# Return loads in one go, thinner scatters, and three stores behind four loads

## The edit

It has four parts. The return loads of the second group get a buffer each: twelve tiles go into the area of the result buffers `ys` (named `yb`), the last into a buffer of `yg`; all 26 DMAs are issued in a row, once every result is stored, and are waited for in four batches of three or four tiles. The two results of a token lie side by side in `y_rows`, 2 KB in a piece. The output of the second group is stored from ScalarE's queue, two DMAs for each tile. The scatters of the first group run one in a turn, and two in each third turn. The stores of results 28 to 30, the first group's last, stand behind the loads of units 31 to 34, the second group's first.

```diff
--- before.py
+++ after.py
@@ -213,6 +213,8 @@
         take = carve(HsA_area.rearrange("p t a d -> p (t a d)").bitcast(fp32))
         ys = take(128, YS, D)
         to = take(128, YS, dt=i32)
+
+        yb = HsA_area.rearrange("p t a d -> p (t a d)").bitcast(fp32)[0:P, 0:YS * D].rearrange("p (t k d) -> p t k d", k=2, d=D)
 
         spare = carve(tTt.rearrange("p a k n -> p (a k n)"))(128, UNITS[1])
 
@@ -354,7 +356,7 @@
         u_ld, u_st = sems("u_ld", XS), sems("u_st", -(-UNITS[0] // YB) + -(-UNITS[1] // YB))
         u_T, u_xT, u_w, u_m1, u_g, u_m2, u_y = (sem("u_T"), sem("u_xT"), sem("u_w"), sem("u_m1"), sem("u_g"), sem("u_m2"),
                                                 sem("u_y"))
-        y_ld, y_back, y_acc, x_out = sems("y_ld", YG), sems("y_back", YG), sem("y_acc"), sem("x_out")
+        y_ld, y_back, y_acc, x_out = sems("y_ld", YG), sems("y_back", 4), sem("y_acc"), sem("x_out")
         q_go, q_mlp, q_moe = sem("q_go"), sem("q_mlp"), sem("q_moe")
         q_w, q_z, q_tab, q_iota, q_idx, q_oh, q_mm, q_add = (sem("q_w"), sem("q_z"), sem("q_tab"), sem("q_iota"), sem("q_idx"),
                                                              sem("q_oh"), sem("q_mm"), sem("q_add"))
@@ -448,6 +450,14 @@
             g = unit_group[q]
             nth = (q - unit_base[g]) // YB
             return u_st[nth + (-(-UNITS[0] // YB) if g else 0)], 16 * min(YB, UNITS[g] - nth * YB)
+
+        def both_results(t):
+            at = t - GROUPS[1][0]
+            return yb[:, at, :, :] if at < YS // 2 else yg[:, at - YS // 2, :, :]
+
+
+        BACK = [GROUPS[1][0] + GROUPS[1][1] * k // 4 for k in range(5)]
+        back_of = {t: k for k in range(4) for t in range(BACK[k], BACK[k + 1])}
 
         def group_end(t):
             g = group_of[t]
@@ -613,37 +623,38 @@
                 sp.wait_ge(u_y, q + 1)
                 sp.dma_start(ys_dram[q * 128:(q + 1) * 128, :], ys[:, q % YS, :]).then_inc(st_block(q)[0], 16)
 
-            y_rows = y_dram[0:2 * P * GROUPS[1][1], :].rearrange("(k n) d -> n k d", k=2)
+            y_rows = y_dram[0:2 * P * GROUPS[1][1], :].rearrange("(n k) d -> n (k d)", k=2)
 
             def load_results(t):
-
                 at = (t - GROUPS[1][0]) * P
-                if t == GROUPS[1][0]:
-                    for q in range(unit_base[1], NUNIT, YB):
-                        sp.wait_ge(*st_block(q))
-                sp.wait_ge(y_acc, t - YG + 1)
                 for r in (slice(0, WIDE), slice(WIDE, P)):
-                    sp.dma_start(yg[r, t % YG, :, :], y_rows[at + r.start:at + r.stop, :, :]).then_inc(y_back[t % YG], 16)
-
-            def store_out(t):
+                    sp.dma_start(both_results(t)[r, :, :].rearrange("p k d -> p (k d)"),
+                                 y_rows[at + r.start:at + r.stop, :]).then_inc(y_back[back_of[t]], 16)
+
+
+
+            def stores_behind(q):
+                if q == unit_base[1] - 1:
+                    return range(q - 4, q - 2)
+                if q == unit_base[1] + 3:
+                    return range(unit_base[1] - 3, unit_base[1])
+                return [q - 4] if 4 <= q < unit_base[1] else []
+
+            for q in range(NUNIT):
+                load_unit(q)
+                for a in stores_behind(q):
+                    store_unit(a)
+            for t in range(GROUPS[0][1]):
                 sp.wait_ge(y_acc, t + 1)
                 sp.dma_start(out[tile_cols(t), :], x_all[:, t, :]).then_inc(x_out, 16)
-
-            for q in range(NUNIT):
-                load_unit(q)
-                if 0 <= q - 4 < UNITS[0]:
-                    store_unit(q - 4)
-            for t in range(GROUPS[0][1]):
-                store_out(t)
+            for g in range(2):
+                for q in range(unit_base[g], unit_base[g] + UNITS[g], YB):
+                    sp.wait_ge(*st_block(q))
             for t in range(GROUPS[1][0], NT):
                 load_results(t)
-                if t - GROUPS[1][0] >= YG - 1:
-                    store_out(t - YG + 1)
-            for t in range(NT - YG + 1, NT):
-                store_out(t)
             sp.wait_ge(g_bad, 1)
             slow = sp.value_load(bad[0:1, 0:1], min_val=0, max_val=1)
-            sp.wait_ge(x_out, 16 * NT)
+            sp.wait_ge(x_out, 16 * (GROUPS[0][1] + 2 * GROUPS[1][1]))
 
 
             with sp.If(slow):
@@ -1621,11 +1632,12 @@
                 if t < GROUPS[1][0]:
                     dve.wait_ge(y_ld[t % YG], 32 * (t // YG + 1))
                 else:
-                    dve.wait_ge(y_back[t % YG], 32 * ((t - GROUPS[1][0]) // YG + 1))
+                    dve.wait_ge(y_back[back_of[t]], 32 * (BACK[back_of[t] + 1] - BACK[back_of[t]]))
                 dve.wait_ge(t_acc, t + 1)
                 acc = x_all[:, t, :]
-                step(v.scalar_tensor_tensor(acc, yg[:, t % YG, 0, :], wts[:, 0, t:t + 1], acc, ALU.mult, ALU.add))
-                v.scalar_tensor_tensor(acc, yg[:, t % YG, 1, :], wts[:, 1, t:t + 1], acc, ALU.mult, ALU.add).then_inc(y_acc, 1)
+                y2 = yg[:, t % YG, :, :] if t < GROUPS[1][0] else both_results(t)
+                step(v.scalar_tensor_tensor(acc, y2[:, 0, :], wts[:, 0, t:t + 1], acc, ALU.mult, ALU.add))
+                v.scalar_tensor_tensor(acc, y2[:, 1, :], wts[:, 1, t:t + 1], acc, ALU.mult, ALU.add).then_inc(y_acc, 1)
 
             def combine_beside(q):
 
@@ -1982,6 +1994,12 @@
                     if 0 <= q - 14 < NT:
                         tok_acc(q - 14)
 
+
+            for t in range(GROUPS[1][0], NT):
+                act.wait_ge(y_acc, t + 1)
+                for r in (slice(0, WIDE), slice(WIDE, P)):
+                    act.dma_start(out[t * P + r.start:t * P + r.stop, :], x_all[r, t, :]).then_inc(x_out, 16)
+
             act.wait_ge(g_bad, 1)
             slow = act.value_load(bad[0:1, 0:1], min_val=0, max_val=1)
             with act.If(slow):
@@ -2124,7 +2142,7 @@
                 pool.wait_ge(g_bad, 1)
 
                 first, n = GROUPS[1]
-                g.iota(hrow[:, first:first + n, D:D + 1], pattern=[[P, n], [0, 1]], base=0, channel_multiplier=1,
+                g.iota(hrow[:, first:first + n, D:D + 1], pattern=[[2 * P, n], [0, 1]], base=0, channel_multiplier=2,
                        allow_small_or_imprecise_dtypes=True)
                 g.memset(euler[:, :], math.e)
                 g.iota(iota_q[:, :], pattern=[[1, QM]], base=0, channel_multiplier=0, allow_small_or_imprecise_dtypes=True)
@@ -2151,7 +2169,7 @@
 
             def second_rows(first, n):
                 ids = tok[:, first:first + n, D:D + 1]
-                mark(g.tensor_scalar(ids, ids, float(P * GROUPS[1][1]), None, ALU.add))
+                mark(g.tensor_scalar(ids, ids, 1.0, None, ALU.add))
 
 
             def gather(t):
@@ -2196,7 +2214,7 @@
                     hb(1, t)
                 if 0 <= turn - AT[2] - 4 < NT:
                     hb(2, turn - AT[2] - 4)
-                some_scatters(2, turn)
+                some_scatters(2 if turn % 3 == 0 else 1, turn)
                 if turn == AT[2]:
                     token_constants()
                 if turn == first_end + 6:
```

## The computation

```python
xn = layernorm(x)
h = xn
for l in range(3):                                   # graph layers, 9375 edges
    z = (1 + eps[l]) * h + segment_sum(h[src], dst)
    h = relu(layernorm(relu(z @ W1[l] + b1[l]) @ W2[l] + b2[l] + h))
x = x + h + mixer(xn)                                # attention over channels, then an MLP
tokens = layernorm(x)                                # 3125 x 256
p = softmax(tokens @ router_w.T)                     # 8 experts, the best 2 of each token
out = x + tokens + sum over the 2 experts of weight * (gelu(tokens @ w1[e] + b1[e]) @ w2[e] + b2[e])
```

## The kernel as it stood

| what | value |
|---|---|
| time, median of 3 | 1149.8 us (1143.27 to 1152.92) |
| profiled execution: time, span | 1142.72 us, 1141.0 us |
| TensorE busy | 1005.1 us, 88% |
| VectorE busy | 681.3 us, 60% |
| ScalarE busy | 375.3 us, 33% |
| GpSimd busy | 455.4 us, 40% |
| DMA moved | 66.62 MB, mean 58 GB/s |

### Its profile

How to read it: one execution, slowest core, us unless ns; L and a number is a source line. 1 busy time by engine, 2 the same in 40 slices (tenths; PEclk the granted TensorE clock), 3 DMA queues, 4 the chain that set the end, 5 groups by cost and what they waited for, 6 DMA issues and landing times.

```text
span 1141.0 us, 20689 instructions
## 1 busy us (share of the span) xinstructions
PE 1005.1 (88%) x7153; PEld 764.0 (67%) x7153; DVE 681.3 (60%) x1664; ACT 375.3 (33%) x1102; POOL 455.4 (40%) x635
## 2 busy tenths in 40 slices
PE   7999999789999999997898999999988988898840
PEld 5688987567888888854465467556655667787730
DVE  7565356778999999422476234237754575456634
ACT  3332322344555555512132022102211132564410
POOL 7275554200243443324243123123337524728770
PEclk9899999899999999999999899999998998999985
DMA  8300120004330000000500000310003203654455
GB/s 208 133 12 1 12 58 17 23 2 172 104 47 1 2 2 1 2 1 1 143 1 1 1 1 1 122 60 1 1 3 97 72 10 90 177 146 139 131 163 176
DMA packets 77070, 66.62 MB, mean 58 GB/s; under 512 B 28665, under 2 KB 73093, under 8 KB 76882
## 3 DMA queue, kind: packets, MB, share of 16 engines
q1 hardware_dynamic: 65906, 51.34, 15.8%
q0 software_dynamic: 11056, 13.90, 4.6%
HBM read 40.72 MB, written 32.81 MB: 64 GB/s over the span
## 4 chain that ended last, share of the span: by engine, by line
PE 57%; DVE 14%; POOL 10%; issue 7%; ACT 5%; DMA 4%; SPq 2%; DVEq 0%; POOLq 0%; ACTq 0%
PE bank L919 18%; PE bank L811 5%; PE bank L824 5%; PE bank L1026 4%; PE bank L952 4%; PE bank L1037 4%; PE bank L895 4%; PE bank L938 3%; POOL xs_rows L2149 2%; DMA arena<-xs_rows 2%; DVE arena L1402 2%; PE bank L788 2%; POOL work L2108 2%; DMA arena<-y_rows 2%; POOL small L2025 1%
## 5 line engine op out<-in xcount | busy, mean ns | idle before, releaser
L895 PE MATMUL bank<-arena,HsA 125*128 125x250 fp8e4 (+1 forms) x1200 | 160.5, 274 | 0.0
L919 PE MATMUL bank<-arena,tokens 125*128 125x500 fp8e4 (+2 forms) x700 | 143.8, 357 | 0.0
L919 PE MATMUL bank<-arena,HsA 125*128 125x500 fp8e4 (+2 forms) x700 | 143.0, 356 | 0.0
L2024 POOL TENSOR_SCALAR small<-small 125x1 f32<-125x1 f32 x75 | 26.8, 358 | 260.3 <-DVE small L1445 189.8
L1878 ACT ACTIVATE arena<-bank 125x500 fp8e4<-125x500 f32 (+1 forms) x175 | 95.2, 551 | 82.7 <-PE bank L876 81.4
L895 PEld LDWEIGHTS bank<-arena,HsA 125*128 125x128 f16 x1200 | 109.8, 97 | 15.2
L919 PEld LDWEIGHTS bank<-arena,tokens 125*128 125x128 f16 x700 | 68.2, 98 | 62.2 <-issue 4.2
L1402 DVE TENSOR_TENSOR arena<-arena 128x1024 f16<-128x1024 f16 x150 | 107.8, 735 | 2.0 <-PE bank L876 1.6
L919 PEld LDWEIGHTS bank<-arena,HsA 125*128 125x128 f16 x700 | 68.5, 100 | 59.5 <-issue 2.3
L1439 DVE TENSOR_TENSOR work<-bank,rows_area 125x256 f32<-125x256 f32 x75 | 31.7, 423 | 113.2 <-PE bank L952 112.3
L2099 POOL TENSOR_TENSOR small<-small 125x1 f32<-125x1 f32 x50 | 29.0, 580 | 151.2 <-DVE small L1448 151.0
(11 more groups left out here) (266 smaller groups left out, 1847.6 us busy)
## 6 DMA issues: line engine op xcount, KB each, us to landing
xs_rows<-in_x SPq DMA_DIRECT2D x2, 3125.0 KB
arena<-xs_rows SPq DMA_DIRECT2D x33, 128.5 KB, 2.7
arena<-in_L_ffn_w SPq DMA_DIRECT2D x16, 256.0 KB, 3.9
arena<-xs_rows SPq DMA_DIRECT2D x31, 128.0 KB, 3.6
ys_rows<-HsA SPq DMA_DIRECT2D x31, 128.0 KB
h_rows<-rows_area SPq DMA_DIRECT2D x5, 625.0 KB
acc_rows<-tokens SPq DMA_DIRECT2D x5, 625.0 KB
tokens<-acc_rows SPq DMA_DIRECT2D x5, 625.0 KB
```

The costliest lines, as they stand in the source:

```text
L895: ins = mm(bank[4 + f][:, 0:w * P], lhsT=HsA[:, i, part, f * 128:(f + 1) * 128], rhs=table(at, w, i), start=(i == 0 and part == 0), stop=( ...
L919: ins = mm(bank[b][:, 0:w * P], lhsT=hs_of(l)[:, i, part, f * 128:(f + 1) * 128], rhs=table(at, w, i), start=(i == 0 and part == 0), stop= ...
```

## A guess before measuring

The prediction took return loads to pace the tail and GpSimd to pace layer 3's routing twice. Gains of 7 us (tail) and 1.5 us (border) less 1 us (routing) made 7.5 us, so 1142 us, range 1131 to 1151.

## Measured

The kernel now needs 0.82% less time.

The change took 1138.22 us (median of 8 runs, 1134.17 to 1143.12) where the kernel before, timed beside it, took 1146.78 us (8 runs, 1141.74 to 1152.92): ratio 0.9918, 95% interval 0.9894 to 0.9942. The ratios here are those on record and not the quotients of two medians (1138.22/1146.78 is 0.9925); a gain is 8.6 us by these medians and 9.4 us by the ratio. The profiled execution took 1136.81 us with a span of 1135.1 us, 5.9 us shorter than the span before.

The account below looks back on a forecast made before the run.

Parts of the forecast that it names:

- the end of the kernel: After the last result write: without the four-buffer loop the span ends at 1133 to 1135, 6 to 8 us less.
- The steps inside the end: Return loads to span end: 26 issues end near 1121, landing 3 to 5 us later, sums 4 us, store 4.4 us.
- The routing stretch: Routing of layer 3, paced by GpSimd: stalls partly hidden, first unit later, nearly equal; net cost 1 us.
- the thinner scatters: Routing of layer 3: 24 scatters over 18 turns instead of 12 hide 0 to 8 us of GpSimd's stalls.
- the late first unit: After the last two scatters: first unit ready about 934, while TensorE wanted it at 927.05; cost 7 us.
- The border of the groups: Second group's third load, issued only at 1016.93 behind a waiting store: issued earlier it gives back 1 to 2 us.
- its largest term: Tail after the last result write, counted as 7 us gained in the sum.
- The two other terms: Border between the groups, 1.5 us gained, and routing of layer 3, 1 us lost.
- The other side: Routing stalls stay, first unit costs 7 us plus lower clock, tail gives only 4 us: 1153 us; slower by over 1%: 0.09.

## Afterwards

### Why the prediction was right in sum, and wrong in two of its terms

The forecast was 1142 us, 7.5 us less than the 1149.8 us known then. Measured were 1138.22 us, inside the range of 1131 to 1151, at a ratio of 0.9918, or 0.0082 x 1146.78 = 9.4 us less (8.6 us by the medians). Of the 3.8 us between 1142 and 1138.22, 3.0 come from the time of the kernel before, 1146.78 us in the runs beside the change. The interval of the ratio lies on both sides of a gain of 1%, for which the forecast had 0.37 and for less of it 0.54.

**The main cause is the end of the kernel, and it was forecast rightly.** After the last result is written nothing runs but loads, sums and stores. Before, the loads went round a loop of four buffers: a pair of loads could leave only when the tile four places earlier had been summed, behind the store of that tile in SyncE's queue, and the sums waited for the loads, 8.8 us together. It took 29.6 us from the first of these loads to the end, with the DMA engines 61 to 69% busy in the middle of it. With a buffer for every tile, the loads in one row and the stores on ScalarE's queue it took 22.9 us, with the engines 94 and 98% busy in the middle, and one such wait of 1.59 us. The forecast was 6 to 8 us; the two profiles show 6.7 us, and the new end alone, without the other parts, took 1140.26 us against 1147.07 us, ratio 0.9934 (0.991 to 0.9957), 6.8 us by the medians and 7.6 us by the ratio. The Trainium skill, "DMA: Bandwidth & Descriptors", section "Anatomy of one DMA — SWDGE (gpsimd) path", which is on DMAs issued by GpSimd, states that DMA engines do not wait on semaphores and that any such wait happens on the issuing sequencer before dispatch. By that rule what waits is the issuing queue and not the DMA engines. The trace agrees: SyncE stood 0.65 us between a pair of loads and the next store, and the DMA engines had a third of their time free. Which is worth more, the buffers or the second queue, no run separates; the program argues for the buffers, as each load waited for the same sum as the store ahead of it.

**The steps inside the end.** 26 issues of 0.37 us were forecast to end near 1121; they ended at 1122.2, from a start 0.75 us later. The last landing was forecast 3 to 5 us behind that; it came at 1127.56, 5.3 us behind the end of the last issue. A load that took 2.72 us to land at the start of the old end took 5.69 us here; this fits the full DMA engines, which the forecast had not priced. The last sums took 3.7 us and the last stores 1135.1 - 1131.3 = 3.8 us, where 4 and 4.4 were forecast.

**The routing stretch was mis-sized.** The step was: the thinner scatters hide 0 to 8 us of GpSimd's stalls, the late first unit costs 7 us, the two are nearly equal, net cost 1 us. The runs show a net gain: with the thin scatters alone the kernel took 1143.22 us against 1147.07 us, ratio 0.996 (0.9946 to 0.9975), 3.9 us by the medians and 4.6 us by the ratio. The term that was too small is the first, put at about 6 us: it measured 9.8 us. From the first routing step on GpSimd to the square root of a tile's normalisation that stands ahead of the last two scatters the same 442 matmuls took 69.42 us where they had taken 79.20. Of these 9.8 us, 5.9 are idle time of TensorE (10.3 to 4.4 us) and 3.9 its busy time (68.9 to 65.0 us), as its granted clock rose from 0.94 to 1.00 of 2.4 GHz on the mean. The three executions with thin scatters took 69.42 us each for this stretch, the five with dense ones 78.9 to 80.9 us.

The forecast had priced GpSimd's stalls alone, and they fell by only 3.7 us, from 4.71 and 2.60 us to 2.18 and 1.45 us. Two things it had put at nothing. With two scatters in a turn GpSimd set the pace by the scatters themselves, which had 32.7% of the chain of waits in this stretch and 5.5% after. And the gaps that GpSimd made in TensorE's work cost more than their length: behind 3.80 us of idling four matmuls took 2.07 us that took 1.03 later.

The cost was nearly as forecast: of the 9.8 us only 3.8 were left when the first unit was transposed, so 6.0 us went to the late scatters and their landing, with a wait of TensorE of 4.50 us. From the square root to the second routing step the granted clock is 0.80 where it was 0.93.

**The border of the groups had the wrong sign.** The step was: the second group's third load (unit 33) goes out late, at 1016.93, and the chain of waits runs 3.15 us through it, so loads issued earlier give 1 to 2 us back. But TensorE's own row at the landing says that it had idled 0.30 us before it. The 3.15 us were the DMA's duration, most of it beside work. And the new order puts one more store, that of the result 27, ahead of the first load of the second group; TensorE then waited 3.03 us for the first unit of that group, which had come without a wait. Moved alone, this order took 1148.11 us against 1147.07 us, ratio 1.0015 (0.9994 to 1.0037), which excludes the forecast gain. GpSimd's first gather came 12.7 and 14.4 us behind the store of result 26 in the two kernels with the new order, and 10.6 to 11.8 us behind it in the six with the old one. What that costs in time stays open: the change with only this part taken back took 1135.84 us, ratio 0.9906 against the 0.9918 of the whole, and the intervals overlap.

So the sum came near because its largest term was right. The two other terms had errors of opposite sign, a net gain of 4.6 us for a cost of 1 and a likely cost of 1 to 2 us for a gain of 1.5, and that they in part cancel is luck. The three parts timed alone give 0.9934 x 0.996 x 1.0015 = 0.9909, which agrees with the 0.9918 of all three.

**The other side** was forecast at 1153 us, if the stalls stayed and the first unit cost all its 7 us. The two stalls fell from 7.3 to 3.6 us together; a wait and a low clock at the first unit did come, and cost less than the stretch had gained (6.0 of 9.8 us).

**What the pairs were worth.** Laid side by side without the rest, the results changed nothing (1147.78 us against 1147.02 us, ratio 1.0015, 0.9997 to 1.0033), since the loop through four buffers and not the DMA engines was the limit. In the new end the stretch takes 24.9 us without them, in one profile, and 22.9, 23.5 and 23.5 us with them, in three; the times (ratio 0.9955 without, 0.9934 with them) have overlapping intervals.

### What to carry to other kernels

When loads run through few buffers at the end of a kernel, look at the DMA share there. Well below 1 while an engine waits for loads meant here that the loop of loads, sums and stores was the limit, and a buffer for each tile with the stores on another queue paid; larger pieces could pay only once the engines were full. In a chain of waits a DMA's length is not the time lost to it: read the idle time in front of the instruction that waited. And a gap in TensorE's work can cost more than its length, when the clock granted behind it is lower: read the granted clock there, as it does not fall behind every gap. To size what a thinner stream of work gives, compare windows of the same work before and after, and split them into idle and busy time.

### What the runs showed of the hardware that was not expected

- In two windows of 5 us behind each other nearly full DMA engines moved 252 and 288 GB/s with reads in pieces of 1 KB (shares 1.03 and 1.04, so the share is good to some per cent only), and 288 and 352 GB/s with pieces of 2 KB (shares 0.94 and 0.98), stores of 1 KB rows among both. In the old end, at shares of 0.61 to 0.69, the size made no difference to the time (1147.78 us against 1147.02 us).
- Two issuing queues did overlap: 26 stores of ScalarE's queue were issued from 1118.34 on, beside the loads of SyncE's. The Trainium skill, "DMA: Bandwidth & Descriptors", section "Issuing engines are not separate DMA queues", states that DMAs of all issuing engines run on the same 16 DMA engines and that a second one saves only the time of issuing. The trace fits it: with both queues at work the common share of the engines reaches 0.98. How much ScalarE's queue saved was not tried alone.
- GpSimd's two stalls between scatters depend on how dense the scatters are: 4.15 to 4.75 us and 2.16 to 3.44 us in the five profiles with two in a turn, 2.18 to 2.20 us and 1.44 to 1.46 us in the three with four in three turns. What causes them no run here shows.
- Two gaps of the same length did not do the same to TensorE's clock. In the kernel before, an idle stretch of 3.04 us that ended at 925.53 was followed from 927.57 by four matmuls that took 2.07 us and not 1.03. In the change, the wait of 3.03 us at the border of the groups was followed by matmuls as fast as ahead of it (granted clock 1.00 from 1017.2 to 1027 us). What decides it no run here shows.
